# Layer 2 of a four-layer graph network: three products of vectors formed on GpSimd, between two gathers, instead of on VectorE

## The chip, the cores and the metric

The kernel runs on one core of a Trainium2 chip. The metric is the device time of one execution in microseconds (us). The core has five instruction streams: TensorE (PE; PEld in the rows is its weight loading), VectorE (DVE), ScalarE (ACT), GpSimd (POOL) and SyncE (SP, which only issues DMAs). They run side by side, each in its own order, and are tied by semaphores.

## What is computed

A graph of 3125 nodes with 160 features each (64 scalars and 32 vectors of 3 components) and 100000 edges goes through four layers. Each layer reads rows of a normalised table at the edges' sources, forms messages, sums them by destination node, updates the nodes and normalises again. The change is in the third of them, called layer 2. Cut to what matters there:

```
msgs = merge(m0 + d0, m1 + d1)                  # linear in the gathered row node_features[col]
agg  = segment_sum(msgs, row)
a0, a1 = split(agg);  x0, x1 = split(node_features)
out0 = einsum('eu,ev,uvw->ew', x0, a0, w000) + INV_SQRT3 * einsum('euk,evk,uvw->ew', x1, a1, w110)
out1 = einsum('eu,evk,uvw->ewk', x0, a1, w011) + einsum('euk,ev,uvw->ewk', x1, a0, w101)
return node_features + merge(out0/.. + ud0, out1/.. + ud1)
```

The term with `w110` needs, for each node, the 32 x 32 products of its vectors with the summed vectors, for each component k: three blocks of 1024 numbers per node, which are then summed over k and multiplied by `w110`.

## The kernel before

Edges are laid out in groups of four tiles of 128 slots. A layer works through 228 groups: 3 ahead and then 25 turns of 9, numbered 0 to 24; two further turns have no groups and finish the nodes. There are three row buffers (slots 0, 1 and 2), so three groups are under way at once. For each group:

- GpSimd waits until the buffer is free (`slot_free`) and starts four indirect DMAs that gather the rows (line 618). Nothing else is in its stream in layer 2.
- VectorE waits for the rows to land, builds the 0/1 matrix of destinations, scaled by the edge's attributes (lines 1349 and 1352, here called the mask), and then adds the previous group's four block sums from PSUM (line 1332). After the third of these it frees that previous group's buffer (line 1339).
- TensorE multiplies mask and rows into PSUM (line 971).

In a turn the nine places are called step 0 to step 8. GpSimd's gather of step g belongs to the group whose mask VectorE builds in its step g, and it uses the buffer of the group three before, which VectorE frees in its step g-2. So gather 6 waits for VectorE's step 4, gather 7 for step 5, gather 8 for step 6, and gather 0 of the next turn for step 7.

Between the groups' work lies the update of 125 nodes (a node tile) per turn, `turn` of the vector block at line 1418. VectorE has, after its mask and additions: in step 0 `multiply` and `sum_up` of part 4 of the previous tile; in step 3 the same of part 5; in step 4 the last addition and statistics of the previous tile (lines 1439 to 1366) and then `pairs` (lines 1374 to 1384), which forms `fin` and the three products into `prod`; in step 6 `multiply` and `sum_up` of parts 0 and 1, in step 7 of part 2, in step 8 of part 3. TensorE turns the products round by 24 matmuls in its step 5 (`turn_pairs`, line 1025), between the groups' matmuls of steps 5 and 6; after each 8 of them it counts `b_pairs_turned`. `multiply(i, 0)` waits for the first 8, since its result takes the place of the first product in `prod`. ScalarE stages the tile's vectors (`b_staged`) in step 3 and copies the turned products from PSUM later.

The order of all of this is written out by hand; no scheduler is involved. `layer_turns` writes turns 0 and 1, loops over 2 to 24, and writes turns 25 and 26. The tile of turn i is worked on from turn i to the start of turn i+1, for i from 1 to 25.

Of the kernel before, what the change touches and what calls it, by code (L numbers as in the profile page):

```python
# [6 lines left out]
ALU = mybir.AluOpType  # L7
# [10 lines left out]
S, V, C3 = 64, 32, 3  # L18
F = S + C3 * V
NB = 25  # L20
BLOCKS = N // NB
NT = 125
PER = NT // NB
NTILES = N // NT
# [6 lines left out]
TURN = 9  # L31
# [30 lines left out]
def program(nc, a, out):  # L62
    with ExitStack() as ctx:
# [98 lines left out]
        def repeat(ap, dim, n):  # L162

            shape = list(ap.shape)
            shape[dim] = n
            return ap.broadcast_to(shape)
# [24 lines left out]
        st_x = area.take(F)  # L191
# [5 lines left out]
        fin = area.take(192)  # L197
# [30 lines left out]
        b_agg = area.take(F)  # L228
        b_h = area.take(F)
# [6 lines left out]
        prod = area.take(3 * V * V)  # L236
# [46 lines left out]
        def bank(n, lo=0, hi=BANK, rows=P):  # L283
            return psum[0:rows, n * BANK + lo:n * BANK + hi]
# [61 lines left out]
        n_fin = sem("n_fin")  # L346
# [7 lines left out]
        b_staged = sem("b_staged")  # L354
# [4 lines left out]
        b_pairs = sem("b_pairs")  # L359
        b_pairs_turned = sem("b_pairs_turned")  # L360
        b_pairs_copied = sem("b_pairs_copied")
        b_summed = sem("b_summed")
# [191 lines left out]
        @block.gpsimd  # L554
        def _(pool):
            pool.iota(iota_row[:, :], [[1, P]], base=0, channel_multiplier=0,
                      allow_small_or_imprecise_dtypes=True).then_inc(consts_ready, 1)
            pool.iota(iota_tiles, [[1, TILES]], base=0, channel_multiplier=0,
                      allow_small_or_imprecise_dtypes=True).then_inc(consts_ready, 1)
            pool.memset(ones[:, :], 1.0).then_inc(consts_ready, 1)  # L560
            pool.memset(ones_b[:, :], 1.0).then_inc(consts_ready, 1)
            pool.wait_ge(consts_ready, 4)
            pool.affine_select(out=ident[:, :], in_=ones[:, :], compare_op=ALU.is_equal, fill=0.0, base=0,
                               pattern=[[-1, P]], channel_multiplier=1).then_inc(consts_ready, 1)
            pool.affine_select(out=before_b[:, :], in_=ones[:, :], compare_op=ALU.is_gt, fill=0.0, base=0,
                               pattern=[[1, P]], channel_multiplier=-1).then_inc(consts_ready, 1)
            pool.affine_select(out=upto_b[:, :], in_=ones[:, :], compare_op=ALU.is_ge, fill=0.0, base=0,
                               pattern=[[-1, P]], channel_multiplier=1).then_inc(consts_ready, 1)

            def scatter_chunk(k, s, c, early, filled=False):  # L570
                stage = (stage_s, stage_d)[k]
                slots = (slots_src, slots_dst)[k]
                if not filled:
                    pool.wait_ge(chunk_loaded[s], 16)
                    pool.sem_clear(chunk_loaded[s])
                    if early:

                        pool.wait_ge(addr_ready, c + 1)
                        pool.tensor_tensor(seen[:, :], ones[:, 0:1], ones[:, 0:1], ALU.mult)
                    pool.tensor_copy(stage[:, s, :, 0].bitcast(I32).rearrange("p (q c) -> p q c", q=4), chunk_cols(key[1 - k], c))  # L580
                    pool.tensor_copy(stage[:, s, :, 1].rearrange("p (q c) -> p q c", q=4), chunk_cols(loc[k], c))
                    pool.tensor_copy(to[:, s, :].bitcast(I32).rearrange("p (q c) -> p q c", q=4), chunk_cols(addr[k], c)).then_inc(chunk_filled[s], 1)
                done = late_filled if filled else chunk_filled
                pool.wait_ge(done[s], 1)
                pool.sem_clear(done[s])
                for j in range(CHUNK):
                    pool.indirect_dma_start(out=slots, out_offset=bass.IndirectOffsetOnAxis(ap=to[:, s, j:j + 1], axis=0),  # L587
                                            in_=stage[:, s, j, :], in_offset=None).then_inc(chunk_scattered[s], 16)

            pool.wait_ge(filled_dram, 32)  # L590

            def first_records(i, first, last):
                for s in range(1 if last else 2):
                    scatter_chunk(0, s, i * 2 + s, True)

            turns(pool, PAIRS, first_records)
            pool.wait_ge(addr_ready, 2 * CHUNKS)
            for c in range(EARLY):
                scatter_chunk(1, c, c, False)
            for layer in range(4):  # L600
                rec = rec_s if layer % 2 == 0 else rec_d
                pool.wait_ge(table_written, TABLES[layer])

                def gather(g, new):
                    s = g % SLOTS
                    third = (1 + g // SLOTS) % SLOTS
                    if s == 0:
                        pool.wait_ge(rec_ready[layer % 2][third], 16)
                        pool.sem_clear(rec_ready[layer % 2][third])
                        if layer == 1:  # L610

                            pool.engine_nop().then_inc(rec_seen, 1)
                    if not new:

                        pool.wait_ge(slot_free[s], 1)
                        pool.sem_clear(slot_free[s])
                    for t in range(GROUP):
                        pool.indirect_dma_start(out=rows_x[:, s, t, :], out_offset=None, in_=table[layer],  # L618
                                                in_offset=bass.IndirectOffsetOnAxis(ap=rec[:, third, s * GROUP + t, 0:1].bitcast(U32), axis=0)
                                                ).then_inc(x_ready[s], 16)  # L620

                for g in range(-AHEAD, 0):
                    gather(g, layer == 0)
                if layer == 0:
                    with pool.Fori(0, NTILES - LATE_TURNS) as i:
                        for g in range(TURN):
                            gather(g, False)
                            if g in (2, 6):
                                scatter_chunk(1, g // 4, i * 2 + (EARLY + g // 4), False, True)
                    with pool.Fori(NTILES - LATE_TURNS, NTILES) as i:  # L630
                        for g in range(TURN):
                            gather(g, False)
                    for c in range(CHUNKS - 3, CHUNKS):
                        scatter_chunk(1, c % 2, c, False)
                else:
                    with pool.Fori(0, NTILES) as i:
                        for g in range(TURN):
                            gather(g, False)
# [262 lines left out]
        def _(pe):  # L901
# [45 lines left out]
            for layer in range(4):  # L947
                kinds, wide, cols = KINDS[layer], WIDE[layer], MIXED[layer]
                high = kinds * wide
                groups, ranks, half = GROUPS * layer, RANKS[layer], RANKS[layer // 2]  # L950
# [67 lines left out]

                def turn_pairs(i):

                    pe.wait_ge(b_pairs, i + half)
                    for m in range(3):
                        for c in range(8):
                            at = m * V * V + c * P
                            last = mm(bank(6 + c // 4, (c % 4) * NT, (c % 4) * NT + NT), prod[0:NT, at:at + P], ident[0:NT, 0:NT],
                                      start=(m == 0 and c % 4 == 0), stop=(m == 2), skip_group_check=True)
                        last.then_inc(b_pairs_turned, 1)
# [134 lines left out]
        def _(dve):  # L1162
# [138 lines left out]
            for layer in range(4):  # L1301
# [66 lines left out]
                if pairwise:  # L1368
                    part_of = [psum[0:NT, (2 + 2 * (c % 2)) * BANK:(4 + 2 * (c % 2)) * BANK] for c in range(6)]

                    def pairs(i):

                        dve.wait_ge(b_staged, i + half)
                        tt(fin[0:NT, 0:F], bank(7, F, 2 * F, NT), b_h[0:NT, :], ALU.add).then_inc(n_fin, 1)
                        for m in range(3):
                            u = repeat(b_h[0:NT, S + m * V:S + m * V + V].rearrange("p (u o) -> p u o", o=1), 2, V)
                            v = repeat(b_agg[0:NT, S + m * V:S + m * V + V].rearrange("p (o v) -> p o v", o=1), 1, V)
                            if m == 0:

                                wait_for(dve, b_summed, i * 6 + (6 * half - 6))  # L1380
                            if m == 2:
                                dve.wait_ge(n_fin, i * 2 + (2 * half - 1))
                                tt(fin[0:NT, 0:F], fin[0:NT, 0:F], st_x[0:NT, :], ALU.add).then_inc(n_fin, 1)
                            last = tt(prod[0:NT, m * V * V:(m + 1) * V * V].rearrange("p (u v) -> p u v", v=V), u, v, ALU.mult)
                        last.then_inc(b_pairs, 1)
# [208 lines left out]
```

## Time and profile before

| | |
|---|---|
| median of 3 runs | 7809.93 us (7807.46 to 7818.14) |
| the profiled execution's own time | 7821.4 us |
| its span in the trace | 7819.7 us |
| VectorE busy | 4915.6 us, 63% |
| GpSimd busy | 5203.9 us, 67% |
| TensorE busy | 4905.9 us, 63% |
| stretch 5150 to 6590 us (layer 2): VectorE, GpSimd busy | 1140.8 us, 874.1 us |

The engines' shares of the whole span are means over stages with different limits, so for the change only the stretch of layer 2 counts. The busy time of GpSimd leaves out about 0.3 us in front of each indirect DMA, in which it makes the next one ready.

### The profile page before, as it was taken

To read this page: it belongs to the slowest core of one execution; us is meant where nothing else is said; L and a number is where in the kernel's file an instruction comes from. 1 tells how busy PE (TensorE), PEld (TensorE's weight loads), DVE (VectorE), ACT (ScalarE), POOL (GpSimd) and SP (SyncE) were. 2 spreads that over 40 slices of the span, in tenths; PEclk is the share of its full clock that TensorE was granted. 3 is DMA by queue.
4 is the path that set the end of the run, shared out by engine and by line. 5 is a ranking of instruction groups with operands and counts; after the bars stand their busy time and mean duration, and the time that the engine had idled before them with its cause. 6 is when DMAs were issued, how large, how long until landed. Compare 5 with 4: busy or idle time off the path is not lost.

```text
span 7819.7 us, 100562 instructions
## 1 busy us (share of the span) xinstructions
PE 4905.9 (63%) x26618; PEld 3106.7 (40%) x26618; DVE 4915.6 (63%) x10772; ACT 1038.5 (13%) x3160; POOL 5203.9 (67%) x5438
## 2 busy tenths in 40 slices
PE   6447440155455555566888888857777766666665
PEld 1001000134344434444555555545555554454444
DVE  8999993145455545566677777658888886444443
ACT  0000000001011111111333333211111111011100
POOL 0778777677777777766566666466666664777775
PEclk9999999966666666677899999868787886556655
DMA  6000000222222222233233333632222224333336
GB/s 207 4 4 2 4 4 3 65 62 62 60 64 62 62 59 65 62 56 62 72 78 79 76 81 76 61 64 56 55 55 56 56 55 51 93 94 94 93 95 62
DMA packets 522657, 483.23 MB, mean 62 GB/s; under 512 B 350752, under 2 KB 429918, under 8 KB 520670
## 3 DMA queue, kind: packets, MB, share of 16 engines
q0 software_dynamic: 225280, 329.68, 21.0%
q1 hardware_dynamic: 284310, 144.74, 7.6%
q10 hardware_dynamic: 13000, 8.00, 0.3%
q8 instruction: 31, 0.51, 0.0%
q14 instruction: 36, 0.29, 0.0%
HBM read 405.94 MB, written 76.11 MB: 62 GB/s over the span
## 4 chain that ended last, share of the span: by engine, by line
DMA 29%; POOL 18%; PE 18%; issue 17%; DVE 16%; DVEq 2%; SPq 1%; ACT 0%; POOLq 0%; another core or an unknown queue 0%; ACTq 0%
DMA common<-slots_src 12%; POOL slots_src L587 8%; POOL common L618 7%; DMA late<-slots_dst 6%; DVE sums L1332 5%; DVE late L1403 4%; DMA common<-table,common 4%; DMA common<-table,late 3%; PE psum L965 3%; PE psum L964 3%; DMA late<-in_attrs 3%; PE psum L1130 3%; POOL slots_dst L587 2%; PE psum L1119 2%; DVE late L1397 2%
## 5 line engine op out<-in xcount | busy, mean ns | idle before, releaser
L971 PE MATMUL psum<-common 128*125 128x160 f32 (+1 forms) x5472 | 1444.8, 426 | 2059.0 <-DVE sums L1332 1762.3
L618 POOL DMA_INDIRECT common<-table,common x1824 | 1783.4, 978 | 907.8 <-issue 476.9
L618 POOL DMA_INDIRECT common<-table,late x1824 | 1742.0, 955 | 959.0 <-issue 491.3
L971 PEld LDWEIGHTS psum<-common 128*125 128x125 f32 (+1 forms) x5472 | 1175.8, 264 | 2391.1 <-DVE sums L1332 1862.5
L1332 DVE TENSOR_TENSOR sums<-sums,psum 125x160 f32 (+2 forms) x3648 | 1163.3, 319 | 339.9 <-PE psum L971 30.5
L587 POOL DMA_INDIRECT slots_src<-late x784 | 880.0, 1122 | 275.2 <-issue 230.9
L587 POOL DMA_INDIRECT slots_dst<-late x784 | 754.8, 963 | 243.1 <-issue 206.4
L1349 DVE TENSOR_TENSOR common<-common,iota_row 128x100 f32<-128x100 f32 x456 | 120.3, 264 | 1152.5 <-DMA common<-table,common 1143.4
L1349 DVE TENSOR_TENSOR late<-late,iota_row 128x128 f32<-128x128 f32 (+1 forms) x456 | 126.9, 278 | 670.6 <-DMA common<-table,late 660.6
L936 PE MATMUL psum<-sums,upto_b 128*128 128x504 bf16 x392 | 235.6, 601 | 493.4 <-DVE sums L1257 493.4
L1193 DVE TENSOR_TENSOR sums<-sums,iota_row 128x504 bf16<-128x504 f32 x784 | 497.5, 690 | 0.2
L964 PE MATMUL psum<-late,common 128*96 128x64 f32 x1824 | 342.5, 271 | 170.5 <-DVE sums L1332 164.8
L965 PE MATMUL psum<-late,common 128*32 128x160 f32 x1824 | 437.3, 323 | 0.0
L964 PEld LDWEIGHTS psum<-late,common 128*96 128x96 f32 x1824 | 252.1, 168 | 362.5 <-DVE sums L1332 216.6
L1485 DVE TENSOR_TENSOR late<-common,psum 128x128 f32<-128x128 f32 (+2 forms) x1140 | 384.7, 387 | 0.0
L936 PEld LDWEIGHTS psum<-sums,upto_b 128*128 128x128 bf16 x392 | 40.7, 104 | 789.4 <-DVE sums L1257 789.4
L968 PE MATMUL psum<-late,common 128*32 128x96 f32 x5472 | 345.5, 266 | 0.0
L1403 DVE TENSOR_TENSOR late<-psum,late 125x1536 f32<-125x1536 f32 x200 | 341.6, 1750 | 1.2 <-PE psum L1016 0.6
L1415 DVE TENSOR_REDUCE late<-late 125x48 f32<-125x3072 f32 x100 | 335.3, 3353 | 3.4
L1499 DVE TENSOR_TENSOR late<-common,psum 128x256 f32<-128x256 f32 x228 | 96.0, 421 | 361.2 <-PE psum L1130 361.2
L1001 PE MATMUL psum<-mix,common 32*125 32x160 f32 (+1 forms) x900 | 309.7, 431 | 0.0
L1257 DVE TENSOR_TENSOR sums<-psum,sums 128x504 f32<-128x504 f32 x392 | 267.7, 683 | 66.6 <-issue 30.1
(223 smaller groups left out, 7694.5 us busy)
## 6 DMA issues: line engine op xcount, KB each, us to landing
late<-slots_dst SPq DMA_DIRECT2D x152, 420.0 KB, 3.4
slots_dst<-late SPq DMA_DIRECT2D x1, 32025.0 KB, 92.5
common<-table,common POOLq DMA_INDIRECT x1824
common<-table,late POOLq DMA_INDIRECT x1824
late<-in_attrs SPq DMA_DIRECT2D x49, 544.0 KB, 5.1
slots_src<-late POOLq DMA_INDIRECT x784
slots_dst<-late POOLq DMA_INDIRECT x784
common<-slots_src SPq DMA_DIRECT2D x152, 36.0 KB, 1.9
```

The lines of the kernel that those rows point to most:

```text
L587: pool.indirect_dma_start(out=slots, out_offset=bass.IndirectOffsetOnAxis(ap=to[:, s, j:j + 1], axis=0), in_=stage[:, s, j, :], in_offset= ...
L618: pool.indirect_dma_start(out=rows_x[:, s, t, :], out_offset=None, in_=table[layer], in_offset=bass.IndirectOffsetOnAxis(ap=rec[:, third, ...
L964: mm(o[0:96, 0:S], hs[:, V:P], m[:, F:F + S], start=opens, stop=False, skip_group_check=True)
L965: mm(o[96:P, :], hs[:, 0:V], m[:, 0:F], start=opens, stop=True, skip_group_check=True)
L968: last = mm(three(o[c * V:c * V + V, S:F]), hs[:, V + c * V:2 * V + c * V], piece, start=False, stop=True, skip_group_check=True)
L971: last = mm(o[0:high, :], hot[:, s, t, 0:high], rows_x[:, s, t, :], start=opens, stop=True, skip_group_check=True)
L1001: last = mm(o[:, 0:cols], g_hi[:, at], mix_at(layer, k, P, V, 0, cols), start=False, stop=(k == kinds - 1), skip_group_check=True)
L1193: tt(in_b[:, s], repeat(blk.rearrange("p (q c) -> p q c", q=4)[:, :, bass.ds(quad, 1)], 2, BUCKETS), repeat(iota_row[:, 0:BUCKETS].rearran ...
L1332: tt(blk_sums, blk_sums, bank(t // 2, F * (t % 2), F * (t % 2) + F, high), ALU.add).then_inc(added, 1)
L1403: last = tt(prod[0:NT, :].rearrange("p (m w d u) -> p m w d u", m=3, d=2, u=V)[:, :, :, d, :], repeat(part_of[c][:, d * BANK:d * BANK + BA ...
L1415: reduce(b_red[0:NT, S:F].rearrange("p (m w) -> p m w", m=3)[:, :, (c - 4) * 16:(c - 3) * 16], prod[0:NT, :].rearrange("p (m w u) -> p m w ...
L1485: return tt(o, rows, repeat(wps[:, :, lo:lo + V].rearrange("p t (o n) -> p t o n", o=1), 2, n), ALU.mult)
```

## The change

In layer 2 alone, VectorE no longer forms the three products of the vectors. It forms `fin` by two additions and goes on to step 5. GpSimd forms the products instead, by three instructions in each turn from 1 to 24, behind the four gathers of its step 7 and ahead of those of step 8, and for tile 25 behind its last gather. TensorE waits for the first addition into `fin` as well as for the products, since both use bank 7 of PSUM. Layer 0, which has the same code for VectorE, is left alone.

```
+                elif layer == 2:
+                    def pairs(i):
+
+                        pool.wait_ge(b_staged, i + NTILES)
+                        pool.wait_ge(b_summed, i * 6 + (6 * NTILES - 6))
+                        for m in range(3):
+                            u = repeat(b_h[0:NT, S + m * V:S + m * V + V].rearrange("p (u o) -> p u o", o=1), 2, V)
+                            v = repeat(b_agg[0:NT, S + m * V:S + m * V + V].rearrange("p (o v) -> p o v", o=1), 1, V)
+                            last = pool.tensor_tensor(prod[0:NT, m * V * V:(m + 1) * V * V].rearrange("p (u v) -> p u v", v=V), u, v, ALU.mult)
+                        last.then_inc(b_pairs, 1)
+
+                    for g in range(TURN):
+                        gather(g, False)
+                    with pool.Fori(1, NTILES) as i:
+                        for g in range(TURN):
+                            gather(g, False)
+                            if g == 7:
+                                pairs(i)
+                    pairs(NTILES)
...
                 def turn_pairs(i):
 
+                    if layer == 2:
+
+                        pe.wait_ge(n_fin, i * 2 + (2 * half - 1))
                     pe.wait_ge(b_pairs, i + half)
...
                         dve.wait_ge(b_staged, i + half)
                         tt(fin[0:NT, 0:F], bank(7, F, 2 * F, NT), b_h[0:NT, :], ALU.add).then_inc(n_fin, 1)
+                        if layer == 2:
+
+                            dve.wait_ge(n_fin, i * 2 + (2 * half - 1))
+                            tt(fin[0:NT, 0:F], fin[0:NT, 0:F], st_x[0:NT, :], ALU.add).then_inc(n_fin, 1)
+                            return
```

On GpSimd the end of the loop body of layer 2 reads, before (line 618 gathers, "ISA" rows are waits and semaphore clears):

```order
L609 ISA [waits rec_ready00]
L616 ISA [waits slot_free0]
L618 DMA common<-table,common 128x160 x4
L616 ISA [waits slot_free1]
L618 DMA common<-table,common 128x160 x4
L616 ISA [waits slot_free2]
L618 DMA common<-table,common 128x160 x4
L636 REGISTER_ALU
L636 COMPARE_AND_BRANCH
```

and in the changed kernel, where line 643 is the product:

```order
L609 ISA [waits rec_ready00]
L616 ISA [waits slot_free0]
L618 DMA common<-table,common 128x160 x4
L616 ISA [waits slot_free1]
L618 DMA common<-table,common 128x160 x4
L638 REGISTER_ALU
L639 ISA [waits b_staged]
L643 TENSOR_TENSOR late<-late 125x1024 [waits b_summed]
L643 TENSOR_TENSOR late<-late 125x1024 x2
L616 ISA [waits slot_free2]
L618 DMA common<-table,common 128x160 x4
```

The three products stand behind gather 7 and in front of gather 8. On VectorE the end of step 4 and the mask of step 5 read, in the loop of layer 2 before:

```order
L1374 TENSOR_TENSOR common<-psum,late 125x160 [waits b_staged]
L1384 TENSOR_TENSOR late<-late 125x1024 [waits b_summed]
L1384 TENSOR_TENSOR late<-late 125x1024
L1382 ISA
L1383 TENSOR_TENSOR common<-common 125x160 [waits n_fin]
L1384 TENSOR_TENSOR late<-late 125x1024
L1349 TENSOR_TENSOR common<-common,iota_row 128x4x25 [waits x_ready2]
```

and in the changed kernel, where lines 1396 and 1400 are the additions into `fin` and 1371 is the mask:

```order
L1396 TENSOR_TENSOR common<-psum,late 125x160 [waits b_staged]
L1399 ISA
L1400 TENSOR_TENSOR common<-common 125x160 [waits n_fin]
L1371 TENSOR_TENSOR common<-common,iota_row 128x4x25 [waits x_ready2]
```

Three instructions have left VectorE; the two additions follow each other directly, with the wait of the second on the first between them.

## Rows read from the trace of the kernel before

**Rows 1.** The page: busy time, share of the span and instructions of each engine.
```profile
PE 4905.9 (63%) x26618; PEld 3106.7 (40%) x26618; DVE 4915.6 (63%) x10772; ACT 1038.5 (13%) x3160; POOL 5203.9 (67%) x5438
```

**Rows 2.** Stretches: the whole of layer 2, then 3.8 us of one turn.
```profile
core 0: us, PE busy (x) PEld busy (x) DVE busy (x) ACT busy (x) POOL busy (x), PEclk, DMA share, GB/s
...
5150.00:6590.00 1440.00, 1012.22 (x4918) 733.04 (x4918) 1140.80 (x1981) 199.35 (x598) 874.11 (x879) 0.80 0.27 54
...
5602.70:5606.50 3.80, 3.80 (x21) 3.80 (x20) 2.03 (x6) 0.00 (x0) 2.89 (x4) 0.55 0.19 43
```

**Rows 3.** Timeline of VectorE, one turn from step 4 on: start, us, idle before.
```profile
5592.20 0.25 DVE L1349 TENSOR_TENSOR common<-common,iota_row 128x100 f32<-128x100 f32 x1
...
5594.62 0.33 DVE L1439 TENSOR_TENSOR common<-common,late 125x160 f32<-125x160 f32 x1
5594.98 0.33 DVE L1358 BATCH_NORM_STATS2 common<-common 125x6 f32<-125x160 f32 x1
...
5595.95 0.33 DVE L1374 TENSOR_TENSOR common<-psum,late 125x160 f32<-125x160 f32 x1
5596.19 2.35 DVE L1384 TENSOR_TENSOR late<-late 125x1024 f32<-125x1024 f32 x2
...
5599.83 0.26 DVE L1349 TENSOR_TENSOR common<-common,iota_row 128x100 f32<-128x100 f32 x1
...
5603.10 0.27 DVE L1349 TENSOR_TENSOR common<-common,iota_row 128x100 f32<-128x100 f32 x1 [0.82 <-DMA common<-table,common]
...
5603.89 1.68 DVE L1332 TENSOR_TENSOR sums<-sums,psum 125x160 f32 x4
5606.56 1.23 DVE L1397 TENSOR_TENSOR late<-psum,late 125x1024 f32<-125x1024 f32 x1 [0.99 <-PE psum L1025]
...
5639.75 0.27 DVE L1349 TENSOR_TENSOR common<-common,iota_row 128x100 f32<-128x100 f32 x1 [4.33 <-DMA common<-table,common]
...
5648.85 0.25 DVE L1349 TENSOR_TENSOR common<-common,iota_row 128x100 f32<-128x100 f32 x1
```

**Rows 4.** Timeline of GpSimd in the same turn: gathers 6, 7 and 9.
```profile
5595.02 0.94 POOL L618 DMA_INDIRECT common<-table,common  x1 [3.56 <-DVEq L1339]
5596.27 1.96 POOL L618 DMA_INDIRECT common<-table,common  x1 [0.30 <-issue]
...
5599.90 1.00 POOL L618 DMA_INDIRECT common<-table,common  x1 [0.30 <-issue]
5602.65 0.94 POOL L618 DMA_INDIRECT common<-table,common  x1 [1.75 <-DVEq L1339]
...
5614.17 0.95 POOL L618 DMA_INDIRECT common<-table,common  x1 [1.75 <-DVEq L1339]
```

**Rows 5.** Groups by line, VectorE, 20 turns from 5252.9 to 6384 us.
```profile
L1397 DVE TENSOR_TENSOR late<-psum,late 125x1024 f32<-125x1024 f32 x80 | 97.5, 1218 | 14.8 <-PE psum L1025 14.8
```

**Rows 6.** Line 1374 in layer 2: count, first and last start.
```profile
L1374 DVE TENSOR_TENSOR common<-psum,late x25: 318/325/325, 5199.0 to 6556.2; 125x160 f32<-125x160 f32 x25
```

**Rows 7.** Timeline of GpSimd: the kernel's start, and scattering with small instructions between.
```profile
0.93 0.23 POOL L556 IOTA iota_row<- 128x128 f32 x1 [0.40 <-POOLq L1582]
1.12 0.88 POOL L558 IOTA sums<- 128x912 f32 x1
...
1007.68 0.96 POOL L587 DMA_INDIRECT slots_src<-late  x1 [0.30 <-issue]
1008.66 0.21 POOL L579 TENSOR_TENSOR seen<-ones 128x1 f32<-128x1 f32 x1
...
1010.08 1.00 POOL L587 DMA_INDIRECT slots_src<-late  x1 [0.82 <-POOL late L582]
```

**Rows 8.** Timeline of TensorE: the turning of the pairs in the same turn.
```profile
5602.98 7.15 PE L1025 MATMUL psum<-ident,late 125*128 125x125 f32 x48
```

**Rows 9.** Timeline of VectorE in turn 25, which has no groups.
```profile
6556.24 0.33 DVE L1374 TENSOR_TENSOR common<-psum,late 125x160 f32<-125x160 f32 x1 [1.03 <-ACT late L781]
...
6558.99 1.22 DVE L1384 TENSOR_TENSOR late<-late 125x1024 f32<-125x1024 f32 x1
6563.80 1.22 DVE L1397 TENSOR_TENSOR late<-psum,late 125x1024 f32<-125x1024 f32 x1 [3.59 <-PE psum L1025]
```

## The prediction

> **What bounds the kernel now.** I read the page's first part, then the stretches by stage, then the timelines of VectorE and GpSimd side by side through one turn of layer 2. Over the whole span three engines are busy for about two thirds [rows 1], which says nothing about this change. In the stretch of layer 2 VectorE is busy 1141 of 1440 us, and GpSimd 874 us, to which come about 0.30 us in front of each of some 880 gathers, so about 1140 us too [rows 2]. Neither has much room. The turn takes (6556.2 - 5199.0) / 24 = 56.55 us [rows 6]; the turn that I follow starts at x = 5592.20, VectorE's mask of step 4, and the next one at 5648.85, so it takes 56.65 us [rows 3] and can stand for the mean.
>
> The timelines show how they hand over. VectorE starts step 4 at x, frees a buffer on the way, and gather 6 starts at x + 2.82; its end is at x + 8.70 [rows 4]. VectorE's products of the pairs fill x + 3.99 to about x + 7.6; step 5 starts at x + 7.63, and gather 7 waits 1.75 us for its third addition and starts 2.82 us after it, at x + 10.45 [rows 3, 4]. The rows of gather 6 land 2.20 us after GpSimd was done with it, and VectorE waits 0.82 us for them; step 6 starts at x + 10.90 and its additions end at x + 13.37 [rows 3]. Then the first multiplication of the update, which I call M0 (line 1397), starts at x + 14.36, after 0.99 us of waiting for the first third of the turned pairs [rows 3]; over 20 turns that wait is 14.8 / 20 = 0.74 us [rows 5]. From M0 to the next x it is 42.29 us [rows 3]. In these the gathers are again started by what VectorE frees: gather 9 (gather 0 of the next turn) starts 7.61 us after M0, after a wait for VectorE of 1.75 us [rows 3, 4]. So whatever moves M0 moves the rest of the turn with it, and the question is when M0 can start in the changed kernel.
>
> **The change, step by step.** VectorE, step 4: the products go. The second addition into `fin` must wait for the first; for such a wait on its own last result VectorE took 0.36 us from start to start (lines 1439 and 1358), where instructions without one took 0.24 us (lines 1374 and 1384) [rows 3]. So step 5 starts at x + 3.75 + 0.36 + 0.24 = x + 4.35 instead of x + 7.63: 3.3 us less on VectorE. Its third addition lets gather 7 go at x + 4.35 + 2.82 = x + 7.17.
>
> GpSimd, gather 6: it still starts at x + 2.82, since step 4 frees the buffer ahead of the pairs. Its second DMA took 1.96 us instead of 0.94, and started 0.08 us behind VectorE's first product [rows 3, 4]; in all gather 6 took 5.88 us, where 3 x 1.25 + 0.95 = 4.70 us is four undisturbed ones. I take the stretch of 1.18 us for a collision with the products, which goes with them: gather 6 ends at x + 7.52, gather 7 starts 0.30 us later, at x + 7.82 (its buffer has been free since x + 7.17), and ends at x + 12.52. The Trainium skill ("SBUF — State Buffer", Who interferes with whom) holds that VectorE's tensor_tensor did not stall DMAs issued from GpSimd, by the inference that it takes only the shared read interface. By that rule the stretch would have another cause and stay, M0 would come 1.18 us later still, and the sum would be 28 us higher; the row, with its start just behind the product, speaks against it.
>
> GpSimd, the products: a small tensor_tensor started 0.02 us after the end of the indirect DMA in front of it, so instructions follow without overlap and with no switching time [rows 7]; with a register to read I take 0.1 us, and the products start at x + 12.6. What one of 125 x 1024 costs on GpSimd no row shows. The nearest rows are the two iotas, 0.23 us for 128 elements and 0.88 us for 912 [rows 7]: 0.83 ns for each element, with one written stream and 0.12 us fixed. One such stream of 1024 would take 0.97 us, two in a row 1.82 us (the two reads, the write beside them), three in a row 2.67 us. The lower end is one stream for all; VectorE itself takes 1.22 us for the product. I take the middle between two and three streams, 2.25 us, since two operands are read and one result is written and I can't see which of them overlap. Three of them, each overlapping the next by 0.09 us as VectorE's two do (2.35 us for 2 x 1.22, [rows 3, 9]), are 6.57 us: they end at x + 19.2. The Trainium skill ("GPSIMD Engine Reference", Elementwise — side-by-side cycle accounting) has 4497 ns for a tensor_tensor of 2048 f32 elements per partition; an estimate from that page of the skill is 2.25 us for half as many, and the sum by it would be the same.
>
> TensorE: `turn_pairs` stands between the groups' matmuls of steps 5 and 6, so it waits for the products with nothing in front of it. In turn 25, where it had also waited, M0 came 3.59 us after the end of the last product (6558.99 + 1.22 to 6563.80) [rows 9]; in the turn followed here M0 came 3.58 us after the first of these matmuls, at a granted clock of 0.55, which is the lower level, 1.2 GHz [rows 2, 8]. In the changed kernel TensorE stands idle for some 10 us ahead of them, so I take 3.59 us. M0 starts at x + 19.2 + 3.6 = x + 22.8.
>
> VectorE, step 6: the rows of gather 6 land at x + 7.52 + 2.20 = x + 9.72; mask and additions take 2.47 us and end at x + 12.2. It then waits 10.6 us for M0, and nothing else of VectorE's can pass it. So what it saves in step 4 is idle time two steps later.
>
> What is late next: gather 8 starts behind the products after 0.82 us (the gap between small instructions and an indirect DMA [rows 7]), at x + 20.0, and its rows land at x + 20.0 + 4.70 + 2.20 = x + 26.9. Gather 9 is let go at M0 + 7.61 = x + 30.4, and GpSimd is free from x + 24.7 on, so VectorE still sets it; step 8 comes after this too, so gather 8 is in time. The last 42.29 us of the turn stay as they are.
>
> Sum: 22.8 - 14.36 = 8.44 us per turn, for the 24 turns from 1 to 24: 203 us. Turn 25 has no gathers in front: the products can start when VectorE's addition did, at 6556.24, and M0 comes at 6556.24 + 6.57 + 3.59 = 6566.4 instead of 6563.80 [rows 9], 2.6 us more. Together 205 us, so 7821.4 + 205 = 8027 us on the profiled execution. That one was 11.5 us above the median of the runs, so I predict 7810 + 205 = 8015 us.
>
> **Rivals.**
> - *Quick products.* If GpSimd needs only one stream's time, three products are 2.73 us, M0 is at x + 18.9, and the turn grows by 4.56 us: 24 x 4.56 - 1 = 108 us, 7918 us. For it: the operands repeat elements, so that little is fetched. Against it: nothing of two inputs at any length is in the trace. 0.10.
> - *Slow products.* If reading repeated elements or two inputs costs more than three streams, say four (3.52 us each), three are 10.4 us and the turn grows by 12.2 us: with turn 25, 300 us, 8110 us. Mask instructions of VectorE that run beside the products would push the same way, but step 6 builds its mask at x + 9.7, before they start. 0.16.
> - *The stretch of gather 6 stays.* The 1.96 us row has another cause than VectorE's products: 205 + 28 = 233 us, 8043 us. 0.05.
> - *The other side: the products hide.* VectorE's relief counts if the products are ready early enough that M0 follows the additions of step 6, at x + 12.2: 2.2 us less per turn, 52 us less, 7758 us. For that they must be done by x + 12.2 - 3.6 = x + 8.6 on GpSimd, and they are no slower than now if done by x + 10.8. But gather 7 alone ends at x + 12.5, so it would take a GpSimd that runs them beside its indirect DMAs. The small instructions that started only at the end of the one in front [rows 7] speak against it. 0.03.
> - *As forecast*, with a product between 1.82 and 2.67 us: by the same sum 7982 to 8046 us. 0.66.
>
> **The numbers.** The likeliest time is 8015 us. The range reaches past the forecast's own into the slower products and the stretch, and a little into the quicker ones: 7965 to 8085 us leaves out most of the quick case, about half of the slow one and the other side, about 2 in 10. A measurement of this kernel can tell about 0.2% (16 us) from no change. All cases but the last rival are slower by more than that; faster 0.02, the same 0.01, slower 0.97.
>
> **What would show it.** In the changed kernel's profile: three tensor_tensor rows on GpSimd behind gather 7, near 2.25 us each (the step I am least sure of); gather 6 without a row of 1.96 us; line 1397's successor with about 10.6 us of idle time in front in each turn of layer 2, released by TensorE's turning of the pairs; a turn of 65 us; no new waits in steps 7, 8 and 0, and the same 4.3 us in step 3. The prediction is wrong if the products take a very different time, if they slow gathers or VectorE's masks, or if GpSimd starts them ahead of the gather's end.

## The result, and the profile after

The changed kernel takes 8007.0 us in the median of 4 runs (7999.95 to 8013.24), against 7812.25 us before (4 runs). The ratio is 1.0254, 95% interval 1.0228 to 1.028: slower by 195 us, where 205 us was predicted. The profiled execution took 8013.24 us with a span of 8011.5 us. The interval of the ratio lies wholly above 1.02.

The turns of layer 2 hold nearly all of it. The first addition into `fin`, now line 1396, in layer 2 (count, least, median and greatest ns, first and last start):

```profile
L1396 DVE TENSOR_TENSOR common<-psum,late x25: 318/325/325, 5194.0 to 6744.8; 125x160 f32<-125x160 f32 x25
```

A turn takes (6744.8 - 5194.0) / 24 = 64.62 us, against 56.55 us before [rows 6]: 8.07 us more, 194 us in 24 turns. The stages in front of it ended 5 us earlier than before (5194.0 against 5199.0 us).

One turn on VectorE, from step 4 (x = 5774.99) to the next step 4; it answers to [rows 3]:

```profile
5774.99 0.25 DVE L1371 TENSOR_TENSOR common<-common,iota_row 128x100 f32<-128x100 f32 x1
...
5778.74 0.33 DVE L1396 TENSOR_TENSOR common<-psum,late 125x160 f32<-125x160 f32 x1
5779.10 0.33 DVE L1400 TENSOR_TENSOR common<-common 125x160 f32<-125x160 f32 x1
5779.34 0.26 DVE L1371 TENSOR_TENSOR common<-common,iota_row 128x100 f32<-128x100 f32 x1
5784.15 0.27 DVE L1371 TENSOR_TENSOR common<-common,iota_row 128x100 f32<-128x100 f32 x1 [2.35 <-DMA common<-table,common]
5797.09 1.23 DVE L1424 TENSOR_TENSOR late<-psum,late 125x1024 f32<-125x1024 f32 x1 [10.48 <-PE psum L1047]
5799.82 1.22 DVE L1424 TENSOR_TENSOR late<-psum,late 125x1024 f32<-125x1024 f32 x1 [0.25 <-PE psum L1047]
...
5831.29 0.26 DVE L1371 TENSOR_TENSOR common<-common,iota_row 128x100 f32<-128x100 f32 x1 [4.35 <-DMA common<-table,common]
...
5840.39 0.25 DVE L1371 TENSOR_TENSOR common<-common,iota_row 128x100 f32<-128x100 f32 x1
```

Step 5 begins at x + 4.35, to the hundredth where the prediction had it. Then VectorE waits 10.48 us in front of M0 (now line 1424), released by TensorE's turning of the pairs. M0 comes at x + 22.10. That is the one large new wait. The wait of step 3 (4.35 us) is the old one. This turn has one small wait more that isn't in the lines: the mask of step 0 starts after 0.85 us, where 0.28 us is usual.

GpSimd in the same turn; it answers to [rows 4]:

```profile
5777.81 0.94 POOL L618 DMA_INDIRECT common<-table,common  x1 [3.53 <-DVEq L1361]
5779.06 0.95 POOL L618 DMA_INDIRECT common<-table,common  x1 [0.31 <-issue]
...
5782.81 0.95 POOL L618 DMA_INDIRECT common<-table,common  x1 [0.30 <-issue]
...
5786.56 0.95 POOL L618 DMA_INDIRECT common<-table,common  x1 [0.30 <-DVEq L1361]
5787.51 5.65 POOL L643 TENSOR_TENSOR late<-late 125x1024 f32<-125x1024 f32 x3
5793.32 0.98 POOL L618 DMA_INDIRECT common<-table,common  x1 [0.16 <-issue]
```

Gather 6 starts at x + 2.82, has lost its row of 1.96 us, and gather 7 runs from x + 7.82 to x + 12.52. The products begin at once behind it and take 5.65 us, to x + 18.17. All of them, and the stretches of TensorE and GpSimd around the turning of the pairs (columns as in [rows 2]):

```profile
L643 POOL TENSOR_TENSOR late<-late x75: 1902/1907/1994, 5204.3 to 6748.7; 125x1024 f32<-125x1024 f32 x75
```

```profile
5793.20:5797.10 3.90, 3.79 (x18) 3.82 (x19) 0.01 (x1) 0.00 (x0) 2.88 (x3) 0.50 0.19 42
```

A product takes 1.91 us. TensorE's matmuls begin at 5793.31, 0.15 us after the last product, and M0 comes 3.93 us after it, at a granted clock of 0.50, the lower of the two levels; VectorE does nothing in this time.

### The profile page after: what moved, and what is told of

Its sections match the earlier page's. It is cut to its first block, busy times and chain, and to the rows that moved or that the text cites. A ratio compares the mean times of both kernels' runs of the same rounds, so it can differ in the third digit from the quotient of the medians.

```text
span 8011.5 us, 100681 instructions
## 1 busy us (share of the span) xinstructions
PE 4921.2 (61%) x26618; PEld 3125.9 (39%) x26618; DVE 4847.8 (61%) x10697; ACT 1038.5 (13%) x3160; POOL 5319.9 (66%) x5513
## 4 chain that ended last, share of the span: by engine, by line
DMA 34%; POOL 19%; PE 18%; issue 14%; DVE 12%; DVEq 2%; SPq 1%; ACT 0%; POOLq 0%; another core or an unknown queue 0%; ACTq 0%
DMA common<-slots_src 20%; POOL slots_src L587 8%; POOL common L618 7%; DMA late<-slots_dst 5%; DVE sums L1354 4%; DVE late L1430 3%; PE psum L984 3%; DMA common<-table,common 3%; PE psum L983 3%; DMA late<-in_attrs 3%; DMA common<-table,late 3%; PE psum L1152 2%; PE psum L1047 2%; POOL slots_dst L587 2%; PE psum L1141 2%
## 5 line engine op out<-in xcount | busy, mean ns | idle before, releaser
L990 PE MATMUL psum<-common 128*125 128x160 f32 (+1 forms) x5472 | 1419.9, 421 | 1990.3 <-DVE sums L1354 1692.3
L618 POOL DMA_INDIRECT common<-table,common x1824 | 1754.0, 962 | 994.8 <-issue 473.4
L990 PEld LDWEIGHTS psum<-common 128*125 128x125 f32 (+1 forms) x5472 | 1157.3, 260 | 2316.7 <-DVE sums L1354 1801.1
L1047 PE MATMUL psum<-ident,late 125*128 125x125 f32 x2400 | 341.9, 313 | 236.7 <-POOL late L643 236.7
L1047 PEld LDWEIGHTS psum<-ident,late 125*128 125x128 f32 x2400 | 336.5, 229 | 244.8 <-issue 244.8
L1424 DVE TENSOR_TENSOR late<-psum,late 125x1024 f32<-125x1024 f32 x200 | 243.8, 1219 | 250.6 <-PE psum L1047 250.3
```

The costliest lines, as they stand in the source:

```text
L990: last = mm(o[0:high, :], hot[:, s, t, 0:high], rows_x[:, s, t, :], start=opens, stop=True, skip_group_check=True)
```

## Experiments

Two theories were set against each other. **Theory A**: the cost is the date at which the last product is ready, since M0 waits for it and everything behind M0 moves with it. **Rival B**: the cost is GpSimd's time for the products, wherever they stand. In the results, a turn of layer 2 is the time between the first and the last of the 25 additions into `fin`, divided by 24, in the one execution of each kernel that was profiled. M0 is read in one turn near 5700 us, and the table at the end has its mean over the 24 turns beside it. Each ratio is against the kernel before, run beside the experiment (7807.7 us in the median for experiments 1 to 4, 7798.55 us for 5 to 7), with its 95% interval. Executions of the kernel before scatter by about 20 us (the standard deviation of 29 of them is 22 us), so small differences are read from the turn. None of the seven differs from the kernel before by 2%.

**1. All three products behind gather 5.**

```
-                            if g == 7:
+                            if g == 5:
                                 pairs(i)
```

> All three products stay on GpSimd, but stand behind gather 5 instead of gather 7, where GpSimd idles 3.56 us before. Theory A (the cost is the date at which the last product is ready, since the first multiplication of the update, M0, waits for it): the products run from x+0.1 to x+5.8, gather 6 starts at x+6.0 instead of x+2.8, its rows land at x+12.9, and M0 follows the additions of step 6 at x+15.3 instead of x+14.1 in the mean before: about 1.2 us per turn, 28 us in all, so 7840 us. VectorE's addition at line 1466 (two operands in SBUF) may be held until the products end; that is hidden. Rival B (the cost is GpSimd's time, 5.65 us of products a turn and what follows from them, wherever they stand): 24 x 5.65 = 136 us or more, 7948 to 8007 us.

Measured: 7865.06 us, ratio 1.0061 (1.0041 to 1.0081); a turn of 58.20 us. The same three products on the same engine now cost 1.65 us per turn instead of 8.07. M0 is at x + 15.25, as Theory A has it, and it doesn't wait for TensorE: the products delay gather 6, whose rows step 6 needs. Rival B, with at least 136 us, is ruled out. The turn is 0.5 us longer than expected, since M0 came later in some turns, at about x + 18 in the first and the last two; in the mean it is at x + 15.68. The median is 25 us above the 7840 us expected, which these turns explain in part only. VectorE's second mask instruction and GpSimd's three products, in the turn that starts at 5743.23:

```profile
5743.52 2.22 DVE L1374 TENSOR_TENSOR common<-common 128x400 f32<-128x400 f32 x1
```

```profile
5743.40 6.08 POOL L643 TENSOR_TENSOR late<-late 125x1024 f32<-125x1024 f32 x3 [0.87 <-DMA common<-slots_src]
```

The mask instruction took 2.22 us instead of 0.58, and the three products 6.08 us instead of 5.65. The third experiment has such a row of the mask too.

**2. One product on GpSimd, behind gather 7; two on VectorE.** (`b_first` is a new semaphore that TensorE waits for in `turn_pairs`.)

```
-                        for m in range(3):
+                        for m in range(1):
...
-                        last.then_inc(b_pairs, 1)
+                        last.then_inc(b_first, 1)
...
+                        pe.wait_ge(b_first, i)
...
-                        for m in range(3):
+                        for m in range(1 if layer == 2 else 0, 3):
```

> GpSimd forms one of the three products, behind gather 7; VectorE forms the other two in step 4 as before. Theory A: gather 7 starts at x+9.3 and ends at x+14.0, the product ends at x+15.9, M0 follows 3.9 us later at x+19.9: 5.5 to 5.8 us per turn, 132 to 138 us, so about 7947 us. Most of the change's cost is there with a third of its work. Rival B (GpSimd's time): 24 x 1.9 = 46 us, 7858 us.

Measured: 7943.25 us, ratio 1.017 (1.0151 to 1.0188); a turn of 62.25 us, 5.70 us more than before. M0 of one turn:

```profile
5725.79 1.23 DVE L1421 TENSOR_TENSOR late<-psum,late 125x1024 f32<-125x1024 f32 x1 [6.20 <-PE psum L1049]
```

With x = 5705.70 this is x + 20.09, and x + 19.82 in the mean of the turns, against an expected x + 19.9. A third of the moved work brings 70% of the cost: most of it is the place behind gather 7, not the work.

**3. The same one product behind gather 5.**

```
-                            if g == 7:
+                            if g == 5:
```

> As the one before, but the product stands behind gather 5, in idle time of GpSimd. Theory A: it runs from x+0.1 to x+2.0, before gather 6 can start; VectorE's step 4 is 1.1 us shorter, the pairs are ready earlier, and M0 follows the additions of step 6 at x+13.4 instead of x+14.1 in the mean: 0.7 us less per turn, 17 us less, 7795 us. Rival B: 24 x 1.9 = 46 us more, 7858 us.

Measured: 7839.95 us, ratio 1.0046 (1.0023 to 1.0068); a turn of 57.10 us. Both expectations missed: it isn't 46 us slower, but it isn't faster either. The start of step 4 shows why, first on VectorE, then on GpSimd:

```profile
5707.37 0.25 DVE L1373 TENSOR_TENSOR common<-common,iota_row 128x100 f32<-128x100 f32 x1
5707.65 2.22 DVE L1376 TENSOR_TENSOR common<-common 128x400 f32<-128x400 f32 x1
5709.80 1.67 DVE L1356 TENSOR_TENSOR sums<-sums,psum 125x160 f32 x4
...
5721.79 1.23 DVE L1421 TENSOR_TENSOR late<-psum,late 125x1024 f32<-125x1024 f32 x1
```

```profile
5707.53 1.91 POOL L644 TENSOR_TENSOR late<-late 125x1024 f32<-125x1024 f32 x1 [0.92 <-DMA common<-slots_src]
5711.84 0.98 POOL L619 DMA_INDIRECT common<-table,common  x1 [2.39 <-DVEq L1363]
```

The product starts at x + 0.16, between the two instructions of the mask. The second of these, with two operands in SBUF, takes 2.22 us instead of 0.58, and ends behind the product. So step 4 frees its buffer 1.65 us later, gather 6 starts at x + 4.47, and M0 comes at x + 14.42. The loss takes up the gain and a little more: M0 is 0.56 us later than before in the mean, and the turn 0.55 us longer. This made a new theory: a **lock**, by which VectorE's instruction with two operands in SBUF and GpSimd's product can't run together, and the later waits for the end of the earlier. The Trainium skill has it so ("SBUF — State Buffer", Who interferes with whom): such an instruction contends with a GpSimd instruction that reads SBUF, and the first holds the shared interface to its end. This trace agrees: the mask instruction ends at 5709.87, 0.43 us behind the product.

**4. No products at all.** VectorE only waits for `b_summed` and counts `b_pairs`, with an `engine_nop` behind the second addition; GpSimd has gathers alone. The kernel leaves out the products and serves for its time only.

```
-                            if g == 7:
-                                pairs(i)
-                    pairs(NTILES)
...
+                            dve.wait_ge(b_summed, i * 6 + (6 * half - 6))
...
+                            dve.engine_nop().then_inc(b_pairs, 1)
```

> Nobody forms the products in layer 2 (left out of the computation; what stands in their buffer is turned round instead); VectorE's step 4 and GpSimd's stream are otherwise those of the changed kernel. It is the most that hiding them could give. Theory A: gather 6 is not stretched, its rows land at x+9.7, M0 follows the additions of step 6 at x+12.2: 1.9 to 2.2 us less per turn than before, 46 to 52 us, 7763 us. If the row of 1.96 us in gather 6 isn't due to VectorE's products, gather 6 keeps it, M0 is at x+13.4, and the time is 7795 us. Rival D (VectorE's busy time bounds the turn): 3.3 us less per turn, 7733 us.

Measured: 7760.28 us, ratio 0.9935 (0.9917 to 0.9954); a turn of 54.65 us, 1.90 us less than before. VectorE has 3.3 us less to do per turn, but the turn doesn't shrink by that (Rival D). GpSimd's gather 6, complete:

```profile
5739.07 0.94 POOL L618 DMA_INDIRECT common<-table,common  x1 [3.52 <-DVEq L1358]
5740.32 0.94 POOL L618 DMA_INDIRECT common<-table,common  x1 [0.30 <-issue]
5741.56 0.95 POOL L618 DMA_INDIRECT common<-table,common  x1 [0.31 <-issue]
5742.81 0.94 POOL L618 DMA_INDIRECT common<-table,common  x1 [0.30 <-DVEq L1358]
```

Without VectorE's products the row of 1.96 us is gone. In this kernel GpSimd has no products either, so it is VectorE's that had stretched the indirect DMA.

**5. One product behind gather 5 and behind the mask of step 4.** The kernel of experiment 3, with one wait more (`hot_ready` counts VectorE's finished masks):

```
+                        if not isinstance(i, int):
+                            pool.wait_ge(hot_ready, i * TURN + (GROUPS * 2 + AHEAD + 4 + 1))
```

> One product on GpSimd behind gather 5, as in the third experiment, but it also waits until VectorE has built the mask of step 4. There it had started at x+0.16, and the second mask instruction, which has two operands in SBUF, took 2.22 us instead of 0.58. Theory A with a lock (of two instructions that need VectorE's second read path the later one waits for the earlier to end): the product runs from x+1.0 to x+2.9, the mask keeps its 0.58 us, the addition at line 1463 waits 0.5 us, which is hidden, gather 6 starts at x+3.1, and M0 at x+13.5 to x+13.7: a turn of layer 2 takes 55.8 to 56.0 us instead of 57.10 there and 56.55 before, the kernel 13 to 18 us less than before. Rival E (the slower mask has another cause, such as a product that runs at the same time as anything else of VectorE's): the mask or the addresses behind it stay slow and the turn stays at 57 us or more.

Measured: 7776.88 us against 7798.55 us of the kernel before, ratio 0.9963 (0.9945 to 0.9981): faster than both kernels of this study, by 22 us in the medians. A turn takes 55.17 us, which would be 33 us in 24 turns. VectorE, then GpSimd:

```profile
5744.61 0.25 DVE L1375 TENSOR_TENSOR common<-common,iota_row 128x100 f32<-128x100 f32 x1
5744.89 0.57 DVE L1378 TENSOR_TENSOR common<-common 128x400 f32<-128x400 f32 x1
...
5747.03 0.61 DVE L1465 TENSOR_TENSOR common<-common,late 125x160 f32<-125x160 f32 x1
...
5748.88 1.27 DVE L1410 TENSOR_TENSOR late<-late 125x1024 f32<-125x1024 f32 x1
...
5757.17 1.23 DVE L1423 TENSOR_TENSOR late<-psum,late 125x1024 f32<-125x1024 f32 x1
```

```profile
5745.55 1.91 POOL L646 TENSOR_TENSOR late<-late 125x1024 f32<-125x1024 f32 x1 [1.72 <-DMA common<-slots_src]
5747.61 0.98 POOL L619 DMA_INDIRECT common<-table,common  x1
5748.90 0.96 POOL L619 DMA_INDIRECT common<-table,common  x1 [0.30 <-issue]
```

The mask has its 0.57 us again, and the addition that the product overlaps takes 0.61 instead of 0.33 us, as the lock has it; Rival E falls. M0 comes at x + 12.56, a microsecond earlier than expected, because gather 6 lost its stretch too: its second DMA now started 0.02 us behind the start of VectorE's first product and took 0.96 us. That this was a matter of hundredths wasn't foreseen.

**6. The same, with the second addition into `fin` ahead of the products.**

```
-                            if m == 2:
+                            if m == (1 if layer == 2 else 2):
                                 dve.wait_ge(n_fin, i * 2 + (2 * half - 1))
```

> As the one before, and VectorE's second addition into fin stands ahead of its two products instead of between them. Theory A with a lock: the second DMA of gather 6 starts at x+4.1 to x+4.4 as before, the first product of VectorE at x+4.35 instead of x+3.99, so this DMA is either ahead of it and keeps 0.95 us, or is held for one product as it was. In the first case gather 6 ends 0.8 to 1.0 us earlier and M0 comes 0.5 to 0.8 us earlier than in the one before: a turn of 55.1 to 55.5 us, 25 to 35 us less than the kernel before. In the second the turn stays at about 55.9 us.

Measured: 7770.4 us, ratio 0.996 (0.9942 to 0.9977); a turn of 55.35 us. That can't be told from experiment 5. The turn is in the range of the first case, but not for its reason: M0, expected 0.5 to 0.8 us earlier than in experiment 5, was at x + 12.68 instead of x + 12.56, as there was no stretch left to remove.

**7. The kernel before, with this reordering alone** (`m == (0 if layer == 2 else 2)`).

> The kernel before with only this reordering in layer 2: second addition into fin ahead of all three products, which stay on VectorE. Theory A with a lock: the second DMA of gather 6 starts at x+4.1, ahead of the first product at x+4.35, and keeps 0.95 us; gather 6 lands 0.8 to 1.0 us earlier. But M0 waited for TensorE's turning of the pairs in most turns, and the last product ends 0.1 us later, so M0 moves by 0.1 us either way at most beyond what TensorE's earlier clock gives: a turn of 56.4 to 56.7 us, no change that can be measured. Rival F (gather 6 bounds M0 in every turn): 0.9 us less per turn, 22 us less.

Measured: 7797.32 us, ratio 0.9994 (0.9972 to 1.0017), no change; a turn of 56.34 us. So the reordering alone brings nothing that can be measured, and the gain of experiments 5 and 6 needs the product on GpSimd. How much of that gain is VectorE's shorter step 4 and how much the lost stretch of gather 6 no run separates. The way there was not as expected. VectorE's products, then GpSimd's gather 6, in the turn that starts at 5749.85:

```profile
5754.20 3.48 DVE L1384 TENSOR_TENSOR late<-late 125x1024 f32<-125x1024 f32 x3
```

```profile
5752.67 0.95 POOL L618 DMA_INDIRECT common<-table,common  x1 [3.58 <-DVEq L1339]
5753.92 0.94 POOL L618 DMA_INDIRECT common<-table,common  x1 [0.30 <-issue]
5755.17 1.06 POOL L618 DMA_INDIRECT common<-table,common  x1 [0.30 <-issue]
5756.54 1.97 POOL L618 DMA_INDIRECT common<-table,common  x1 [0.31 <-issue]
```

The second DMA got ahead of VectorE's first product and kept 0.94 us, but the stretch moved to the fourth, which starts just behind VectorE's third product, and gather 6 ended at x + 8.66 instead of x + 8.70.

| kernel | products on GpSimd | turn, us | M0 at x +, one turn | M0, mean of 24 turns |
|---|---|---|---|---|
| before | none | 56.55 | 14.36 | 14.19 |
| changed | 3 behind gather 7 | 64.62 | 22.10 | 22.24 |
| 1 | 3 behind gather 5 | 58.20 | 15.25 | 15.68 |
| 2 | 1 behind gather 7 | 62.25 | 20.09 | 19.82 |
| 3 | 1 behind gather 5 | 57.10 | 14.42 | 14.75 |
| 4 | none at all | 54.65 | 11.57 | 12.01 |
| 5 | 1 behind gather 5 and mask | 55.17 | 12.56 | 12.93 |
| 6 | the same, `fin` ahead | 55.35 | 12.68 | 13.06 |
| 7 | none, `fin` ahead | 56.34 | 14.53 | 14.18 |

Turn less the mean of M0 lies between 42.1 and 42.7 us in all nine, while M0 ranges over 10.2 us. That is the frame of the prediction, that whatever moves M0 moves the rest of the turn with it.

## Why the prediction was right

**The frame: M0 sets the turn.** Right, as the table shows: turn less the mean of M0 is 42.4 us before and in the changed kernel, against the 42.29 us carried over.

**VectorE's step 4, gathers 6 and 7.** Right. Step 5 at x + 4.35, gather 6 from x + 2.82, gather 7 from x + 7.82 to x + 12.52 are the predicted numbers. The stretch of gather 6 went with VectorE's products, as the row said and the Trainium skill's inference did not; experiment 4 confirms it. For these indirect DMAs the measurement decides against that sentence of "SBUF — State Buffer". The rival in which the stretch stays falls. What takes its place shows in one of the 24 turns: a DMA of gather 7 that began beside the mask of step 6 took 1.27 us instead of 0.95, and M0 was at x + 22.43.

**The products.** The order was right and the size too large: 5.65 us instead of 6.57. A product takes 1.91 us, near two streams in a row (1.82 us) and not midway between two and three. The middle was a choice, and the estimate from the Trainium skill ("GPSIMD Engine Reference", Elementwise — side-by-side cycle accounting), 2.25 us, was too large by the same 0.34 us. Quick and slow products fall as rivals; no case with one stream's time or with four was seen.

**TensorE.** Mis-sized the other way: 3.93 us from the last product to M0, where 3.59 had been carried over. The 3.59 us of turn 25 was misread. TensorE had not been waiting for the last product there, which ended at 6560.21, since matmuls of line 1016 kept it busy until 6561.2:

```profile
6557.45 3.78 PE L1016 MATMUL psum<-w_ss,late 64*125 64x512 f32 x8 [0.51 <-issue]
6561.16 5.10 PE L1025 MATMUL psum<-ident,late 125*128 125x125 f32 x39
```

That the figure came near was luck. In the changed kernel 0.15 us pass before the first matmul of the turning, and 3.78 us from there to M0. Before, these matmuls ran at very different granted clocks from turn to turn (columns as in [rows 2], each stretch from the first of them to M0, at x + 13.29 and x + 15.18):

```profile
5376.76:5379.26 2.50, 2.50 (x25) 2.50 (x24) 1.96 (x7) 0.00 (x0) 1.89 (x3) 1.00 0.13 33
5489.91:5493.56 3.65, 3.65 (x19) 3.65 (x19) 1.44 (x6) 0.00 (x0) 2.83 (x3) 0.50 0.28 67
```

The turn that the prediction followed was one of the slower ones (3.58 us). Now TensorE stood idle for 9.64 us ahead of the turning in the turn shown, the clock was 0.50 in every such stretch that was read, and M1, the second multiplication, waited 0.25 us for the second third as well. That the idle time is the cause of the low clock is only argued: no run changed it by itself, and before, the last idle time ahead of these matmuls was alike in the turn at 0.50 (2.66 us) and in that at 1.00 (2.77 us).

**The sum.** 8.44 us per turn less 0.92 for the products, less 0.08 for their start at x + 12.52 instead of 12.6, plus 0.34 for TensorE is 7.78 us, and the two turns followed differ by 22.10 - 14.36 = 7.74 us. The mean of M0 moved by 22.24 - 14.19 = 8.05 us. The 0.3 us between lie in the choice of the turn: before, it had M0 0.17 us later than the mean, and in the changed kernel 0.14 us earlier, as M0 was at x + 25.03 in the first turn. In turn 25, M0 came 6754.58 - 6744.80 = 9.78 us after the first addition, against 7.56 us before [rows 9]: 2.2 us more where 2.6 was predicted. 24 x 8.07 + 2.2 = 196 us, and the medians differ by 195 us. That the total came this near is partly luck: the products were taken 0.92 us too long, which covered 0.34 us too little for TensorE and the 0.3 us of the mean.

**The other side** was ruled out for the right reason: the products began at the end of gather 7 and not earlier. That hiding them could bring about 50 us was right as well (experiment 4: 47 us).

**A collision was named but judged too narrowly.** The prediction said that masks run beside the products would push towards slower, and that step 6 builds its mask before them. In most turns that is so. Near the end of the layer rows land later, and there the trace has this on VectorE and GpSimd:

```profile
6701.86 6.30 DVE L1371 TENSOR_TENSOR common<-common,iota_row 128x100 f32<-128x100 f32 x1 [5.20 <-DMA common<-table,common]
...
6711.97 1.23 DVE L1424 TENSOR_TENSOR late<-psum,late 125x1024 f32<-125x1024 f32 x1 [1.61 <-PE psum L1047]
```

```profile
6702.39 5.65 POOL L643 TENSOR_TENSOR late<-late 125x1024 f32<-125x1024 f32 x3
```

A mask of 0.26 us took 6.30 us and ended just behind the last of three products. It cost nothing, since M0 still had 1.61 us to wait for TensorE. The turn before has such a row too, of 6.12 us. The same lock at another place was what spoiled experiment 3.

Two things here go beyond the lock as it was put there. The row of the mask starts 0.53 us before that of the first product, so by the rows it was the earlier one. And all three products went ahead of it, while in experiment 1 VectorE was held for about one product of three. In turn 25 of the changed kernel, too, VectorE was held for about one product of three:

```profile
6745.16 1.78 DVE L1400 TENSOR_TENSOR common<-common 125x160 f32<-125x160 f32 x1
```

```profile
6744.85 5.74 POOL L643 TENSOR_TENSOR late<-late 125x1024 f32<-125x1024 f32 x3 [29.37 <-ACT late L800]
```

What decides between one product and all of them, no run shows.

## What to carry to other kernels

When work moves to another engine, price its place before its duration: put it on that engine's timeline, find the instruction in front of it, and see when its result is wanted. One product in a gap cost nothing once it kept clear of VectorE's mask, and the same product two gathers later cost 5.7 us per turn. A stream with as much idle time as GpSimd here is not free work space, as its gaps lie where it waits for the very engine that is to be relieved.

## What the runs showed of the hardware

- GpSimd takes 1.91 us for a product of 125 x 1024 f32 with two repeated operands in SBUF; VectorE takes 1.22 us.
- A GpSimd product and a VectorE instruction with two operands in SBUF exclude each other: 0.58 became 2.22 us beside one product. Beside three in a row VectorE was held for about one of them (0.58 became 2.22, 0.33 became 1.78 us) or for all (0.26 became 6.12 and 6.30 us). VectorE's additions with one operand in PSUM kept their time (1.67 us for four, beside the products of experiments 1 and 5).
- VectorE's products with both operands in SBUF also hold back GpSimd's indirect DMAs, by up to one product (1.96 or 1.97 instead of 0.95 us). A shift of some hundredths of a microsecond decides which DMA, or whether any, is held: 0.08 us behind the start of VectorE's product it took 1.96 us, 0.02 us behind it 0.96 us.
- The turning of the pairs needed 2.50 us to its first third at a granted clock of 1.00 and 3.65 to 3.78 us at 0.50.
